# Expert weight copies in 32-row pieces at fixed iterations of the attention loop, and other load times for the weights of later head pairs

## The diff under test

Each copy of 128 rows of an expert weight becomes four copies of 32 rows. Every four iterations of the loop start one such piece of W1 (at the first of the four) and one of W2 (at the second). The projection weights of pair P+2 are loaded at iteration 52 of pair P and scaled at iteration 60, where they were loaded at iteration 0 and scaled at iteration 32. The weights of v come in four pieces of 32 rows, at iterations 4, 8, 12 and 16 of every second pair, and are scaled at iteration 24; they came as one transfer at iteration 0, and were scaled at iteration 32.

```diff
-                def wv_load(d):
+                def wv_load(d, q):
                     if d == 1:
                         e.wait_ge(p_mm, FIRST)
                     if d > 1:
                         e.wait_ge(b_mm, b_count(2 * d - 3))
-                    e.dma_start(out=a_wv, in_=wv[d]).then_inc(wv_in, 16)
+                    e.dma_start(out=a_wv[q * 32:(q + 1) * 32, :], in_=wv[d, q * 32:(q + 1) * 32, :]
+                                ).then_inc(wv_in, 16)
 
                 def wv_scale(d):
-                    e.wait_ge(wv_in, 16 * (d + 1))
+                    e.wait_ge(wv_in, 64 * (d + 1))
...
                 w_load(0)
-                wv_load(0)
+                for q in range(4):
+                    wv_load(0, q)
...
-                for p in range(NPAIR):
-                    for k in range(4):
-                        e.wait_ge(exp_ok, 128 * p + 32 * k + 1)
-                        if k == 0 and p + 2 < NPAIR:
-                            w_load(p + 2)
-                        if k == 0 and p % 2 == 0 and p < 6:
-                            wv_load(p // 2 + 1)
-                        if k == 2 and p + 2 < NPAIR:
-                            w_scale(p + 2)
-                        if k == 2 and p % 2 == 0 and p < 6:
-                            wv_scale(p // 2 + 1)
-                        r0 = (4 * p + k) * 128
-                        e.dma_start(out=w1b[r0:r0 + 128, :], in_=w1t[r0:r0 + 128, :]
+                for u in range(NGRP // 4):
+                    P, t = u // 16, u % 16 * 4
+                    for h in range(2):
+                        e.wait_ge(exp_ok, 8 * u + 2 * h + 2)
+                        if h == 0 and t == 52 and P + 2 < NPAIR:
+                            w_load(P + 2)
+                        if h == 0 and t == 60 and P + 2 < NPAIR:
+                            w_scale(P + 2)
+                        if h == 0 and 4 <= t <= 16 and P % 2 == 0 and P < 6:
+                            wv_load(P // 2 + 1, t // 4 - 1)
+                        if h == 0 and t == 24 and P % 2 == 0 and P < 6:
+                            wv_scale(P // 2 + 1)
+                        r0 = 32 * u
+                        src, dst = ((w1t, w1b), (w2t, w2b))[h]
+                        e.dma_start(out=dst[r0:r0 + 32, :], in_=src[r0:r0 + 32, :]
                                     ).then_inc(idle_st, 16)
-                        e.wait_ge(exp_ok, 128 * p + 32 * k + 17)
-                        e.dma_start(out=w2b[r0:r0 + 128, :], in_=w2t[r0:r0 + 128, :]
-                                    ).then_inc(idle_st, 16)
-                e.wait_ge(idle_st, 16 * (2 + NEXP * 8))
+                e.wait_ge(idle_st, 16 * (2 + NEXP * 32))
```

## What the kernel has to compute

```python
xn = (x - mu) / jnp.sqrt(var + LN_EPS) * gamma        # x is already a layernorm
q, k, v = xn @ Wq, *split(xn @ Wkv)                   # 16 heads of 64
q = apply_rotary(q, cos, sin) * DHEAD ** (-0.5)
k = apply_rotary(k, cos, sin)
kt = einsum('bhnd,hde->bhne', k, W_bilinear)
attn = softmax(einsum('bhid,bhjd->bhij', q, kt), axis=-1)
x = x + einsum('bhij,bhjd->bhid', attn, v) @ Wo
...
w, idx = top_k(ln(x) @ Wg.T + bg, 2); w = softmax(w)
h = relu(einsum('td,ehd->eth', xt, W1) + b1)          # W1: 8 x 2048 x 1024
y = einsum('eth,eoh->eto', h, W2) + b2                # W2: 8 x 1024 x 2048
x = x + einsum('eto,te->to', y, comb)
```

## Baseline

| what | before |
|---|---|
| time, median of 3 runs (range) | 2666.15 us (2647.18 to 2704.42) |
| the profiled execution's own time | 2698.46 us |
| its span (the slowest core) | 2696.9 us |
| spans of the 8 cores | 2647.3 to 2696.9 us |
| busy share of the span: TensorE / ScalarE / VectorE / GpSimd | 74% / 49% / 35% / 17% |
| the attention loop in the span, by its exponentials and matmuls | about 253 to 1592 us |

### Profiler output for the unedited kernel

How to read it: one execution, slowest core, us unless ns; L and a number is a source line. 1 busy time by engine, 2 the same in 40 slices (tenths; PEclk the granted TensorE clock), 3 DMA queues, 4 the chain that set the end, 5 groups by cost and what they waited for, 6 DMA issues and landing times. The chain is left out here.

```text
span 2696.9 us, 51584 instructions; the slowest of 8 cores (2647.3 to 2696.9 us)
## 1 busy us (share of the span) xinstructions
PE 1996.6 (74%) x19289; PEld 1088.2 (40%) x19289; DVE 939.1 (35%) x2408; ACT 1310.6 (49%) x1498; POOL 456.0 (17%) x453
## 2 busy tenths in 40 slices
PE   2444678888888887888787757532788888888996
PEld 1332334443334433334332213221455555555653
DVE  3343354644545546455354224540011111111111
ACT  2324677777777777777778952100111111111110
POOL 2000010000100001000000000223243444444431
PEclk9677898999999989999999988655899999999998
DMA  7223233224332342523233343399999999999994
GB/s 197 71 71 45 51 60 62 60 54 81 68 62 61 56 73 61 77 45 70 58 60 68 64 90 130 17 73 178 302 286 286 283 292 293 292 292 291 286 296 104
DMA packets 75395, 361.61 MB, mean 134 GB/s; under 512 B 15480, under 2 KB 28392, under 8 KB 49136
## 3 DMA queue, kind: packets, MB, share of 16 engines
q0 software_dynamic: 44624, 305.64, 45.6%
q1 hardware_dynamic: 30528, 52.68, 9.6%
HBM read 384.74 MB, written 104.28 MB: 181 GB/s over the span
## 5 line engine op out<-in xcount | busy, mean ns | idle before, releaser
L629 ACT ACTIVATE arena<-PB,arena 128x1024 bf16<-128x1024 f32 x1024 | 1054.3, 1146 | 313.1 <-PE PB L536 287.5
L1292 ACT ACTIVATE arena<-PB,arena 128x256 bf16<-128x256 f32 x368 | 154.5, 471 | 708.7 <-PE PB L1234 708.7
L536 PE MATMUL PB<-arena 64*128 64x512 bf16 x2048 | 328.2, 398 | 70.8 <-ACT arena L629 57.7
L1214 PE MATMUL PB<-arena 128*128 128x512 bf16 x1472 | 354.1, 402 | 0.0
L549 PE MATMUL PB<-arena 128*64 128x512 bf16 x2048 | 331.0, 404 | 16.8 <-DVE arena L814 14.1
L1234 PE MATMUL PB<-arena 128*128 128x256 bf16 x2944 | 326.5, 273 | 1.1 <-DVE arena L1482 1.1
L1234 PEld LDWEIGHTS PB<-arena 128*128 128x128 bf16 x2944 | 288.6, 98 | 40.0 <-issue 1.3
L1482 DVE COPY arena<-PB 128x1024 bf16<-128x1024 bf16 x46 | 31.8, 691 | 558.5 <-PE PB L1198 558.5
L1214 PEld LDWEIGHTS PB<-arena 128*128 128x128 bf16 x1472 | 150.3, 103 | 184.7 <-issue 38.0
L562 PE MATMUL PB<-arena 128*32 128x256 bf16 x4096 | 166.4, 284 | 76.7 <-DVE arena L773 44.5
L483 PE MATMUL PB<-arena 128*64 128x256 bf16 x2688 | 198.6, 293 | 0.5 <-issue 0.5
(11 more groups left out here) (153 smaller groups left out, 1828.6 us busy)
## 6 DMA issues: line engine op xcount, KB each, us to landing
w1b<-w1t POOLq DMA_DIRECT2D x32, 1024.0 KB, 9.5
w2b<-w2t POOLq DMA_DIRECT2D x32, 1024.0 KB, 8.8
arena<-x_roll SPq DMA_DIRECT2D x48, 512.0 KB, 8.7
arena<-arena SPq DMA_DIRECT2D x384, 32.0 KB, 2.1
out<-arena SPq DMA_DIRECT2D x16, 512.0 KB, 42.5
arena<-wp POOLq DMA_DIRECT2D x8, 512.0 KB, 7.1
x2d<-arena SPq DMA_DIRECT2D x16, 256.0 KB
arena<-wv POOLq DMA_DIRECT2D x4, 512.0 KB, 10.2
```

The lines of the kernel that those rows point to most:

```text
L536: r = e.matmul(pb[(n % 3) * 2 + hp], a_k[p % 2][hp * 64:(hp + 1) * 64, j * 128:(j + 1) * 128], a_q[p % 2][hp * 64:(hp + 1) * 64, c * 512:( ...
L629: e.activation(out=a_p[:, (n % NP) * 1024:(n % NP + 1) * 1024], in_=PB[:, (n % 3) * 1024:(n % 3 + 1) * 1024], func=AF.Exp, bias=s_bias[:, ...
L1214: r = e.matmul(pb[3 + 2 * s + oh], e_h[t % 2][:, hf * TS + s * 128:hf * TS + (s + 1) * 128], e_w2[k % NR][:, hq * D + oh * 512:hq * D + (o ...
L1292: r = e.activation(out=e_h[t % 2][:, hf * TS:(hf + 1) * TS], in_=pb[(8 * t + n) % 3][:, hh * TS:(hh + 1) * TS], func=AF.Relu, bias=e_b1[t ...
```

## Forecast, written ahead of the run

TensorE and its waits were taken to bound seven of the loop's eight pairs. Savings of 75 + 25 = 100 us, less 10 us given back, made 2666 - 90 = 2576 us, between 2530 and 2640.

## Measured

The edit saved 4.8% of the run time.

| kernel | median us (range) | runs | ratio to before on the same chip |
|---|---|---|---|
| before | 2674.88 (2647.18 to 2704.42) | 4 | |
| changed | 2541.88 (2534.81 to 2629.81) | 4 | 0.9523, 95% interval 0.9438 to 0.9608 |
| before, on a second chip | 2668.46 (2642.54 to 2724.12) | 7 | |
| changed, on the second chip | 2540.46 (2526.42 to 2550.28) | 4 | 0.9571, interval 0.9499 to 0.9642 |

The change saves 128 to 133 us by the medians. The two profiled executions lie 172 us apart, more than the medians, so a difference between their rows is somewhat larger than what the change saves.

What follows compares the result with a forecast made beforehand.

Steps and rivals of the forecast that it cites:

- What bounds the loop: Attention loop, about 1339 us: in seven of eight pairs TensorE sets the pace, with what holds it up.
- Swaps behind copies: Loop: a 1 MB copy takes 9.5 us, over three iterations; six of a pair's twelve swaps stand behind one.
- A piece holds the engines a quarter as long: DMA engines in the loop: a 256 KB piece should hold them a quarter as long as a 1 MB copy.
- Most of the 151 us of waiting for swaps goes: VectorE's 151.0 us of waiting should mostly go, as pieces start one to three iterations before the next swap.
- 75 of TensorE's 86.5 us before the bilinear form, and a third of its 73.4 us before the row sums: TensorE's waits in the loop: about 75 us saved before using the rotated q, 25 before row sums, 100 together.
- 10 us given back: Loop: 10 us taken off the gain for 192 more issues and for scaling weights just before use.
- The rival: Loop: transfer time mostly fixed, piece 5.9 us, all 84 swaps delayed, about 2750 us; slower by over 2% had 0.06.

## Review

### Why the prediction was right, and where its steps were not

The forecast was 2576 us, within 2530 to 2640, and the time is 2542 us (2540 on a second chip). The cause that it named, swaps held up by copies, is the one that the runs show; which swaps, how long the engines are held and the clock it had wrong or left out, and that its sum came near owes something to luck. **The main cause: whole copies of 1 MB were issued within about 1.5 us of the swaps for the rotary embedding (the transfers that exchange the halves of each head), and in the kernel before five or six of a pair's twelve swaps came late, by 3 to 4 us in the median.** With copies just as large (9.1 us to land) but issued at iterations 5 and 13 of sixteen, VectorE's wait for swaps was 18 us, where it was 168 us with the same copies at iterations 0 and 8 and everything else alike, and the kernel took 0.941 of the time of before instead of 0.997.

- **What bounds the loop** (TensorE and its waits, in the first seven of eight pairs): right. In the mean of the eight cores those seven pairs went from 1204 to 1060 us, 144 of the 168 us by which the profiled spans differ; the last took 129 us before and after. Most of the other 24 us lie behind the loop, which the change does not touch.
- **Swaps behind copies** (copies start at iterations 0, 8, 16 and last three iterations, so that the swaps after 2, 10, 18 stand behind them): the cause was right and the number nearly so, but it was the other half of the swaps. Late were those after iterations 6, 14, 22, 38 and 46, issued just when the next copy started. A swap issued 5 us or more after a copy, and not just ahead of the next, was at most 1.4 us late, but for some first swaps of a pair, where loads of projection weights had pushed the copy's packets towards the swap: the copy's packets keep the DMA engines only 6.4 us (median), its landing takes 9 us, and VectorE comes to a swap 5 to 10 us after its issue. The step that failed is that it took the landing time for the time in which the engines are held, and counted the iterations of ScalarE, which start the copies, and those of VectorE, which start the swaps, as one: the swap after iteration 14 is issued 1.0 to 1.5 us after the copy of iteration 16 starts.
- **A piece holds the engines a quarter as long**: nearer a third, by the trace's packets. A piece is one packet of 16 KB on each DMA engine, and all of them are through in 2.3 us (median); a copy is two of 32 KB on each, through in 6.4 us. So a swap may meet a piece: with the pieces moved two iterations, onto the swaps, the wait was 18 us and the time 0.942 of before.
- **Most of the 151 us of waiting for swaps goes**: two thirds did (47.0 us stayed on the slowest core). The prediction looked at the two pieces ahead of a swap; what reaches a late one is mostly the next two. The first is often issued about 1.1 us after the swap's first transfer, the second some 2 us later, and the swap's last part waits for them. Of the 235 swaps on the eight cores that were over half a microsecond late, 150 had at least 25 of their 128 packets start behind two pieces, of the 437 others 44. With the pieces two iterations later, 18 us stayed.
- **75 of TensorE's 86.5 us before the bilinear form, and a third of its 73.4 us before the row sums**: both sizes were off. The first fell by 42.2 us, to 44.3; about 30 us of it stay even where swaps are hardly ever late (31.2 us with the whole copies in their new place), as VectorE's own three rotation steps end there (after one rotation of before that waited for nothing, TensorE still waited 0.93 us for the third step). The second fell by 51.4 us, where 25 were put down. The sum, 93.6 us, is close to the 100 of the forecast by luck: the two errors cancel.
- **The clock was left out**, and it is the largest term missing from the forecast of 90 us, against 128 to 133 us gained: of the 158 us by which the seven pairs shrank on the slowest cores, 108 us were idle time and 50 us faster matmuls. In the kernel before, TensorE often ran at half clock (1.2 of 2.4 GHz) after a gap of 2 to 5 us. With the gaps went 140 us at half clock (178 to 38 us in the mean of the eight cores), and the same matmuls of the first seven pairs took 930 us in place of 980. The Trainium skill, "TensorE: Matmul & The Clock Gate", in "Part 1: The HAM clock gate", says that "the default state is throttled, and activity releases the throttle"; this trace agrees, with 22 of 34 half-clock stretches on one core that begin within 1.3 us of the end of a gap.
- **10 us given back** for 192 more issues and for the scaling just before use: not seen. GpSimd's busy time in the seven pairs went from 65 to 151 us, but no wait of another engine in the loop is put down to it.
- **The rival** (a transfer's time is mostly fixed, a piece takes 5.9 us, and all 84 swaps are late): a piece took 3.8 to 4.3 us to land and held the engines 2.3 us. The slowdown did not come, but the idea had a grain of truth: 25 to 33 of 84 swaps by core were still over half a microsecond late, by 0.9 to 2.0 us in the median, where it was 37 to 40 swaps and 3.2 to 3.8 us.
- **The load times**, half of the diff, gave nothing that the whole times show: with them alone the kernel took 0.997 of before (0.992 to 1.0025), and with the pieces alone 0.957, as with both (0.952 and 0.957 on two chips). The first of these hides effects that cancel: in the mean of the cores the first swaps of the pairs lost 21 us of waiting, as no loads stood ahead of a copy there, and the swaps after iteration 30 gained 23 us, as the scaling that had kept a copy away from them was gone.

Two things stay open. Pieces two iterations later and whole copies in the clear place came out 0.010 to 0.016 below the changed kernel's ratio, but that was measured on other chips; the waits (18 against 47 us) point the same way. And with the pieces but the old load times, the first seven pairs took 1090 us in the mean of the cores, against 1060 with both, again on different chips: whether the load times are worth something beside the pieces is not shown.

### What to carry to other kernels

When a small transfer on the critical path shares the DMA engines with large ones, look in the timeline at how many microseconds lie between the issue of the small one and that of the nearest large one, not at how long the large one takes to land. Either cut the large one until the time for which it holds the engines is short beside the slack (2.3 us here, with 5 to 10 us from a swap's issue to its use), or issue it about when the small one lands (here 3 to 4 us after the swap's first transfer, mostly): each was enough here without the other. And count a TensorE wait of some microseconds at more than its length, if the granted clock in that stretch is under 1: here 108 us of idle time brought 50 us of faster matmuls with it.

### What the runs showed of the hardware

Of 31 swaps that could be followed packet by packet in the kernel before, all issued from 0.3 us before to 1.5 us after a copy (core 5), 23 had not one of their 128 packets of 1 KB on a DMA engine before the last of the copy's 32 packets had started, although each engine carries two of those one after the other; the others slipped at most 32 through ahead of the copy, and at most 16 between its packets. SyncE's four issues of such a swap took 6.8 us in the median, and 1.8 us otherwise. The Trainium skill, "DMA: Bandwidth & Descriptors", in "Queues, rings and completion order", says that each DMA engine takes turns between the queues for which it has work, a whole packet at a time. By that rule, if each 32 KB packet of the trace is a packet in its sense and the swap's packets wait at the engine, a swap would get in after the first of the two, an estimate of some 3 us from the packets' length here. The trace differs: most swaps came after both, and the measurement decides what a swap is to be charged. Which of the two conditions fails, no row here shows.
